# One kernel for four graph layers: gathers of destination offsets moved, one-hots shared between two engines, block counts in quarters

**Trace summary.** How to read it: one execution, slowest core, us unless ns; L and a number is a source line. 1 busy time by engine, 2 the same in 40 slices (tenths; PEclk the granted TensorE clock), 3 DMA queues, 4 the chain that set the end, 5 groups by cost and what they waited for, 6 DMA issues and landing times. The chain is left out here.

```text
span 9458.0 us, 95018 instructions
## 1 busy us (share of the span) xinstructions
PE 4792.2 (51%) x22004; PEld 3037.4 (32%) x22011; DVE 5653.2 (60%) x9839; ACT 4180.8 (44%) x10474; POOL 5689.9 (60%) x5692
## 2 busy tenths in 40 slices
PE   6210036654333337777777777533335777743333
PEld 3210035543222223344343432222223444422222
DVE  6210088334999979999999974444447898920000
ACT  0760001333333326777777763333323777743332
POOL 3777700001777747777777750477774777757775
PEclk5555578777555557888888885555557999965655
DMA  1020000988777741111111116766662333320102
GB/s 34 4 36 6 4 18 17 294 287 277 244 243 244 244 119 20 21 20 21 20 21 20 21 19 231 219 175 171 173 161 81 107 108 107 107 25 14 14 14 12
DMA packets 344351, 939.23 MB, mean 99 GB/s; under 512 B 158215, under 2 KB 193247, under 8 KB 331252
## 3 DMA queue, kind: packets, MB, share of 16 engines
q0 software_dynamic: 260032, 608.93, 25.2%
q1 hardware_dynamic: 84232, 329.44, 11.0%
HBM read 647.58 MB, written 290.39 MB: 99 GB/s over the span
## 5 line engine op out<-in xcount | busy, mean ns | idle before, releaser
L793 POOL DMA_INDIRECT work<-z_tab,idxz x1632 | 1680.9, 1030 | 1908.1 <-SPq L784 1409.7
L745 PE MATMUL ps<-work 128*128 128x391 bf16 x9792 | 1921.0, 358 | 818.7 <-ACT work L708 692.0
L828 PE MATMUL ps<-work 128*64 128x125 f32 (+2 forms) x4896 | 1106.7, 415 | 2133.1 <-DVE work L1067 1460.6
L803 ACT ACTIVATE work<-iota_n,recs 128x125 bf16<-128x125 f32 x2448 | 753.0, 387 | 2100.0 <-PE ps L828 2047.9
L828 PEld LDWEIGHTS ps<-work 128*64 128x64 f32 (+2 forms) x4896 | 860.9, 190 | 2380.4 <-issue 2296.5
L745 PEld LDWEIGHTS ps<-work 128*128 128x128 bf16 x9792 | 1001.9, 105 | 1745.0 <-ACT work L708 757.2
L708 ACT ACTIVATE work<-work 128x96 bf16<-128x96 bf16 x4488 | 1211.6, 360 | 118.3 <-DVE work L673 115.0
L1060 DVE TENSOR_TENSOR work<-work,basis 128x512 f32<-128x512 f32 x1224 | 772.4, 693 | 719.3 <-DMA work<-z_tab,idxz 717.4
L643 POOL DMA_INDIRECT work<-zl_tab,idx x816 | 856.3, 1049 | 374.5 <-issue 263.2
L294 POOL DMA_INDIRECT rec_tab<-basis,idx x782 | 790.2, 1011 | 350.8 <-issue 246.5
L643 POOL DMA_INDIRECT work<-h_tab,idx x816 | 776.7, 952 | 349.4 <-issue 248.4
(11 more groups left out here) (300 smaller groups left out, 6897.4 us busy)
## 6 DMA issues: line engine op xcount, KB each, us to landing
z_tab<-work SPq DMA_DIRECT2D x100, 1680.0 KB
z_tab<-work SPq DMA_DIRECT2D x100, 700.0 KB
work<-z_tab,idxz POOLq DMA_INDIRECT x1632, 3.9
work<-ew_tab SPq DMA_DIRECT2D x102, 256.0 KB
z_tab<-work SPq DMA_DIRECT2D x100, 195.0 KB
work<-h_tab,idx POOLq DMA_INDIRECT x816
work<-t_tab,idx POOLq DMA_INDIRECT x816, 2.4
work<-zl_tab,idx POOLq DMA_INDIRECT x816, 2.9
```

The source lines that it names most:

```text
L745: mm = pe.matmul(ps[:, 2 * u + h, 0:HW], w, ohr[:, x, k, h * HW:(h + 1) * HW], start=False, stop=False, skip_group_check=True)
L793: gp.indirect_dma_start(rows[:, x, k, :], None, table, bass.IndirectOffsetOnAxis(ap=idx[:, g * G + k:g * G + k + 1], axis=0)).then_inc(s[f ...
L803: o = a.activation(square[:, x, k, :], iota_n[:, :], ACT.Square, bias=srcl[:, bass.ds(g * G + k, 1)], scale=-1.0)
L828: mm = pe.matmul(flat[0:F, bass.ds(to[k], P)], out_of(x, k), local[:, x, k, :], start=False, stop=False, skip_group_check=True)
```

**Old kernel.**

| what | value |
|---|---|
| time, median of 3 (range) | 9464.26 us (9463.66 to 9482.48) |
| the profiled execution | 9459.75 us, span 9458.0 us |
| TensorE busy | 4792.2 us, 51% |
| VectorE busy | 5653.2 us, 60% |
| ScalarE busy | 4180.8 us, 44% |
| GpSimd busy | 5689.9 us, 60% |

**Task.**

```python
h = elu(spline_conv(ones, row, col, basis, idx, stn1_w, stn1_b))
h = elu(spline_conv(h, row, col, basis, idx, stn2_w, stn2_b))
h = elu(h @ stn3_w + stn3_b)
t = h @ stn4_w + stn4_b                                # [3125, 3]
new_pseudo = jnp.clip(pseudo + t[col] - t[row], 0.0, 1.0)
basis2, idx2 = spline_basis(new_pseudo)
return spline_conv(x, row, col, basis2, idx2, conv_w, conv_b)
```

**Change tried.** Three things change. First, the threshold table of the block counts and its one-hots are computed in four quarters of 196 tiles, and TensorE starts on a quarter when it is ready. Second, in the first spline pass ScalarE makes the one-hots of four of each eight tiles, with a square and a relu, and VectorE those of the other four. Third, the destination offsets are not gathered in `e0` for all eight tiles of a group: six gathers for each group stay there (612 in all), and 204 are made by GpSimd in the block of the table `z3`. They land in free columns of `basis`. The addition to the positions, the clip and the spline weights leave `e0` and the node stage, and stand in a block of their own between the table `z3` and `e3`.

```diff
             def _(pe):
-                pe.wait_ge(s["counted"], 1)
                 for k in range(NB):
+                    if k % 2 == 0:
+                        pe.wait_ge(s["counted"], k // 2 + 1)
...
-                done(v.tensor_tensor(reached[:, :, 0:NT], bc(rec[:, :, 0:1], [EP, T, NT]), bc(steps[:, None, :], [EP, T, NT]), ALU.is_ge))
-                v.tensor_tensor(onehot, reached[:, :, 0:NT], reached[:, :, 1:NT + 1], ALU.subtract).then_inc(s["counted"], 1)
+                for few in range(NB // 2):
+                    here = slice(2 * LB * few, 2 * LB * (few + 1))
+                    done(v.tensor_tensor(reached[:, here, 0:NT], bc(rec[:, here, 0:1], [EP, 2 * LB, NT]), bc(steps[:, None, :], [EP, 2 * LB, NT]),
+                                         ALU.is_ge))
+                    v.tensor_tensor(onehot[:, here], reached[:, here, 0:NT], reached[:, here, 1:NT + 1], ALU.subtract).then_inc(s["counted"], 1)
                 done(v.tensor_reduce(idxz[:, 0:T].bitcast(F32), reached[:, :, 0:NT], AX.X, ALU.add))
                 done(v.tensor_scalar(blocks, idxz[:, 0:T].bitcast(F32), -float(P), float(P), ALU.mult, ALU.add))
                 done(v.tensor_tensor(rec[:, :, 1], rec[:, :, 0], blocks, ALU.add))
-                v.wait_ge(s["counted"], 2)
+                v.wait_ge(s["counted"], NB // 2 + 1)
...
+                        if "gp_more" in env:
+                            env["gp_more"](gp, g)
...
+            @block.scalar
+            def _(a):
+                with a.Fori(0, PAIRS1) as i:
+                    for x in range(2):
+                        a.wait_ge(s[f"scattered{x}"], i + 1)
+                        for k in range(DV, D1):
+                            o = a.activation(square[:, x, k - DV, :], iota_n[:, :], ACT.Square,
+                                             bias=srcl[:, bass.ds((2 * i + x) * D1 + k, 1)], scale=-1.0)
+                        o.then_inc(s["squared"], 1)
+                        a.wait_ge(s["squared"], 2 * i + (x + 1))
+                        a.activation(local[:, x, DV:D1], square[:, x], ACT.Relu, bias=1.0, scale=-1.0).then_inc(s[f"onehot{x}"], 1)
 
...
-                        v.tensor_tensor(local[:, x], bc(iota_n[:, None, :], [EP, D1, P]),
-                                        bc(srcl[:, here][:, :, None], [EP, D1, P]), ALU.is_equal).then_inc(s[f"onehot{x}"], 1)
+                        v.tensor_tensor(local[:, x, 0:DV], bc(iota_n[:, None, :], [EP, DV, P]),
+                                        bc(srcl[:, bass.ds((2 * i + x) * D1, DV)][:, :, None], [EP, DV, P]), ALU.is_equal)
...
-                        pe.wait_ge(s[f"onehot{x}"], i + 1)
                         pe.wait_ge(s[f"message{x}"], i + 1)
                         for k in range(D1):
+                            if k == DV:
+                                pe.wait_ge(s[f"onehot{x}"], i + 1)
...
+                if more_gp:
+                    @block.gpsimd
+                    def _(gp):
+                        more_gp(gp)
...
+        EARLY = 6
+        SPLIT = EARLY * (TE // G0)
+        t_early, t_late = sem("t_early"), sem("t_late")
+
+        def gather_t(gp, tiles, landed):
+
+            for t in tiles:
+                gp.indirect_dma_start(t_dst[:, t, :], None, t_tab, bass.IndirectOffsetOnAxis(ap=idx1d[:, t:t + 1], axis=0)
+                                      ).then_inc(landed, 16)
...
-                done(v.tensor_tensor(a3, a3, env["rows"]["t"][:, x], ALU.add))
                 v.tensor_tensor(a3, a3, rows[:, :, 32:35], ALU.subtract)
                 v.tensor_tensor(env["msg"][:, x, :, 8:32].rearrange("p g (u o) -> p g u o", o=3), c1, c3, ALU.add
                                 ).then_inc(s[f"message{x}"], 1)
...
-        edge_phase("e0", G0, 4, 6, (("h", h0_tab, idx1s[:, :], 1, C + 3), ("t", t_tab, idx1d[:, :], 1, 3)),
+            env.update(sp=sp_prog, a_first=hidden, v_begin=v_begin, pe_first=radial, message=message,
+                       gp_more=lambda gp, g: gather_t(gp, range(EARLY * g, EARLY * g + EARLY), t_early))
+
+        edge_phase("e0", G0, 4, 6, (("h", h0_tab, idx1s[:, :], 1, C + 3),),
                    32, dst_q, dst_r, layer0)
...
-                v.tensor_scalar(att3, att3, 0.0, 1.0, ALU.max, ALU.min).then_inc(s["spline"], 1)
-                v.wait_ge(s["spline"], 1)
-                spline_weights(v, s["spline"], 1, att3, False, spline_tmp)
                 v.wait_ge(s["features"], 1)
                 copy_features(v, nodeT)
-        table_block("z3", 32, z3_tab)
+        table_block("z3", 32, z3_tab, more_gp=lambda gp: gather_t(gp, range(SPLIT, TE), t_late))
+        at[0] = 0
+        spline_tmp = (carve(EP, [TE, 3]), carve(EP, [TE, 3]), carve(EP, [TE, 3, 2]), carve(EP, [TE, 2, 2]), carve(EP, [TE]))
+        with nc.Block() as block:
+            moved = sem("n3_moved")
+
+            @block.vector
+            def _(v):
+                v.wait_ge(t_early, 16 * SPLIT)
+                v.wait_ge(t_late, 16 * (TE - SPLIT))
+                v.tensor_tensor(att3, att3, t_dst, ALU.add).then_inc(moved, 1)
+                v.wait_ge(moved, 1)
+                v.tensor_scalar(att3, att3, 0.0, 1.0, ALU.max, ALU.min).then_inc(moved, 1)
+                v.wait_ge(moved, 2)
+                spline_weights(v, moved, 2, att3, False, spline_tmp)
         local_phase("e3", 8, z3_tab, idxz, 7 * 64, 32, spline_conv)
```

More of the change, by code:

```diff
@@ L101, in build @@
         unit = basis[:, 0:TE * 5].rearrange("p (t k) -> p t k", k=5)
+        t_dst = basis[:, TE * 5:TE * 8].rearrange("p (t k) -> p t k", k=3)
         basis8 = basis[:, 0:TE * 8].rearrange("p (t k) -> p t k", k=8)
@@ L924, in build @@
         bask2 = carve(EP, [2, D1, 25])
+        DV = D1 // 2
+        square = carve(EP, [2, D1 - DV, P], BF16)
         assert at[0] <= TE * 9
@@ L1072, in build, with table_block @@
                                                "placed_v", "stored0", "stored1", "stored2", "stored3")}
-        def table_block(name, F, z_tab, more_v=None):
+        def table_block(name, F, z_tab, more_v=None, more_gp=None):
             halves = F == 64
@@ L1376, in message @@
                 n = [0]
-                per = 7
+                per = 6
                 def done(ins):
@@ L1420, in message @@
                 a3 = att3[:, bass.ds(g * G, G), :]
-                v.wait_ge(s[f"t{x}"], 16 * G * i + 16 * G)
-                done(v.tensor_tensor(a3, a3, env["rows"]["t"][:, x], ALU.add))
                 v.tensor_tensor(a3, a3, rows[:, :, 32:35], ALU.subtract)
@@ L1426, in message @@
                 assert n[0] == per
-            env.update(sp=sp_prog, a_first=hidden, v_begin=v_begin, pe_first=radial, message=message)
-        edge_phase("e0", G0, 4, 6, (("h", h0_tab, idx1s[:, :], 1, C + 3), ("t", t_tab, idx1d[:, :], 1, 3)),
+            env.update(sp=sp_prog, a_first=hidden, v_begin=v_begin, pe_first=radial, message=message,
+                       gp_more=lambda gp, g: gather_t(gp, range(EARLY * g, EARLY * g + EARLY), t_early))
+        edge_phase("e0", G0, 4, 6, (("h", h0_tab, idx1s[:, :], 1, C + 3),),
                    32, dst_q, dst_r, layer0)
@@ L1435, in build @@
         wst = carve(128, [2, KN * 32], BF16)
-        spline_tmp = (carve(EP, [TE, 3]), carve(EP, [TE, 3]), carve(EP, [TE, 3, 2]), carve(EP, [TE, 2, 2]), carve(EP, [TE]))
         with nc.Block() as block:
             vec_norm, sca_norm = layer_norm(1)
-            s = {k: sem("n0_" + k) for k in ("sum", "turned", "features", "spline")}
+            s = {k: sem("n0_" + k) for k in ("sum", "turned", "features")}
             @block.sync
```

**Outcome.** Run time stayed within half a per cent, down by 0.33%.

| what | before | after |
|---|---|---|
| median (range), 8 runs each | 9459.16 us (9443.13 to 9482.48) | 9424.69 us (9409.75 to 9442.48) |
| ratio of after to before, 95% interval | | 0.9967 (0.9953 to 0.9980) |
| span of the profiled execution | 9458.0 us | 9408.0 us |
| VectorE busy | 5653.2 us | 5586.9 us |
| ScalarE busy | 4180.8 us | 4370.3 us |

What follows compares the result with a forecast made beforehand. Each part was taken to act in a stage with its own limit: TensorE, VectorE, or GpSimd's gathers with VectorE. Terms -17, -30, -32, +12 and +15 sum to -52 us, giving 9412 us, between 9375 and 9442 us.

Steps and rivals of the forecast that it cites:

- Block counts: In the block counts, TensorE's matmuls start on the first quarter and VectorE's 17.62 us wait goes: -17 us.
- First spline pass: In the first spline pass, half the one-hot work goes to ScalarE, but TensorE leaves only about 0.3 us a group: -30 us.
- e0: In stage e0, two fewer gathers and no add let VectorE use about 0.3 of 0.96 us idle a group: -32 us.
- Late gathers under the table z3: In the table z3, 204 late gathers need 261 us, the stage has 265 and nearly holds them: +12 us.
- The add and the spline weights in a block of their own: Between z3 and e3: norm transposes no longer hidden under spline weights, one more block to enter, one more add: +15 us.
- The rival: In z3, late gathers queue behind stores, 2.6 us each; stage 530 us, total about 9665; slower by over 0.2%: chance 0.04.

**Why the prediction was right in the total and wrong in a part.**

The measured 9424.69 us lies in the forecast range of 9375 to 9442 us and on the forecast side, but the gain is 31 us (34.5 between the medians) and not 52. The main cause of the gain is the first two parts of the change: with the block counts in quarters and the shared one-hots alone the kernel took 9409.36 us, ratio 0.9941. The third part takes some of it back: with the moved gathers alone it took 9508.91 us, ratio 1.0041.

- **Block counts, forecast -17 us, the matmuls starting on the first quarter.** Right: the first spline pass starts 16.8 us earlier, and VectorE's wait of 17.62 us for TensorE's counts is gone.
- **First spline pass, forecast -30 us, as half the one-hots go to ScalarE and TensorE is next.** The mechanism was right, the size small: 0.37 us a group and 37.7 us in all. The floor that was set, 2.02 us of TensorE and 0.3 us of release for each group, was too high. TensorE runs two groups back to back and pauses 0.50 us for both, so a pair takes 4.49 us, 2.25 a group instead of 2.32, which over 102 groups is the missing 8 us.
- **e0, forecast -32 us.** This step failed: e0, the stage that gathers for layer 0 and makes its messages, got 8.7 us shorter, and 6.0 us with the moved gathers alone. That GpSimd's 16 gathers were a limit was right. That VectorE, without two of them and one add, could win 0.3 of its 0.96 us of idle time a group was not: of that time only 0.2 us a group (11.6 us in 1200) was a wait for another engine. The other limit was a loop over three engines: from VectorE's residual over ScalarE's one-hots and placements and TensorE's scatter and radial product to VectorE's next message and residual, 40.6 us for two groups, or 20.3 against the gathers' 20.5. The proof is in pairs. Taking about 0.86 us a group out of ScalarE's work in that loop gave 7.8 us on the kernel before, where GpSimd still made its gathers without a pause, and 21.2 us on the kernel after, where VectorE's own instructions were then next. Without the two gathers a group GpSimd waited 3.0 us a group for VectorE, and VectorE's waits for TensorE in 1200 us rose from 11.6 to 25.9 us. Even the removed add came back as a wait.
- **Late gathers under the table z3, forecast +12 us.** Right in direction, mis-sized: from z3's first store to its last copy it took 276.5 instead of 255.5 us, +21.0 us. The forecast looked at whether the gathers fit in by their pace, and they did; the last was issued at 5862.5 us and the copies went on to 5900. What cost time was not the gathers' end but what they did to the stores. Before, TensorE was the limit of z3, 255.06 us busy of 256 at a granted clock of 0.50 (1.2 GHz), and the stores kept just ahead. With the gathers, the engines that copy TensorE's results waited 82 and 68 times for a store to free its buffer, where before in this stretch they never did, and TensorE's same 256 us of work took 277. With no late gather and all else as in the change, the stretch was 255.6 us. The Trainium skill ("DMA: Bandwidth & Descriptors", Queues, rings and completion order) states that each DMA engine takes turns between the queues that have work, a packet at a time; the trace agrees in that the stores' share of the DMA engines' time fell from 88.6 to 84.8% as the gathers took 6.8%. That sharing the DMA engines is what slowed the stores is read from these shares and not shown by a run of its own.
- **The add and the spline weights in a block of their own, forecast +15 us.** It cost 8.9 us: the time from e0's end to z3's first store fell from 78.4 to 53.0 us, and that from z3's last copy to e3 rose from 7.2 to 41.5. The 8.9 us contain the new add (2.71 us) and a wait of 4.50 us for the transposes, which were hidden under the spline weights before.
- **The rival** of late gathers queued behind the stores at 2.6 us each, for a time of 9665 us, did not come: the 204 gathers began within 266 us, 1.31 us apart.

So the third part, the moved gathers, was forecast to give 5 us net and cost 21 in the changed stages of the kernel after (-8.7 + 21.0 + 8.9), 26 us worse; the first spline pass gave 8 us more than forecast. Together the changed stages gained 33 us instead of 52. That the time still fell into the range, 22 to 89 us under the 9464 us it set out from, is owed in part to these errors offsetting each other: that the third part pays was wrong. Open is why the stages with unchanged code wander by 20 to 30 us between runs (in e3 the difference is the time of GpSimd's gather instructions, 833.2 us in one run and 862.4 in another), and with that some 14 us of the moved gathers' cost.

The two traces as wholes mislead by 17 us here. Only stage marks in several traces show which part of a difference belongs to the change.

**What to carry to other kernels.**

When an engine in a stage never waits, relieving it is worth only the distance to the next limit, and that may be a loop through several engines in which each is idle part of the time. An engine's idle share is no reserve either: count only the part of it that is a wait for another engine. Follow one buffer round such a loop in the timeline and divide by the groups it spans before counting on another engine's idle time; if two limits are close, relieving one gives little until the other is relieved too (8.7 and 7.8 us alone, 29.9 together). Work moved "under" another stage must fit in more than time: if the host stage's stores only just keep up, a little small traffic turns into waits.

**What the runs showed of the hardware.**

The late gathers moved few bytes and took much DMA time. DMA queues of before, 5740 to 5980 us, and of after, 5623 to 5862 us (queue: packets, MB, share of the 16 engines' time):

```profile
q1 hardware_dynamic: 14149, 73.51, 88.6%
...
q1 hardware_dynamic: 13073, 67.98, 84.8%
q0 software_dynamic: 5778, 0.29, 6.8%
```

The gathers' queue in after has 0.4% of the bytes and 7% of the packets' time, about 19 times the stores' time for a byte (6.8 / 0.29 against 84.8 / 67.98). The Trainium skill ("Perfetto Trace Analysis", DMA Optimizations) says that transfers under 2 KB have a significant overhead each; these rows of 12 bytes agree.

An issue of a gather on GpSimd took 0.94 us as a rule, with or without the stores beside it, but two of the late ones took 3.96 and 3.78 us, at 5599 and 5606 us and so ahead of z3's first store at 5623; with the moved gathers alone it was again the third and the sixth gather of the block, with 3.95 and 3.77 us. No run says why.

The pace of e3, which gathers through the same code in each kernel, differed from run to run. Windows of e3 in the kernel before and in the one with all gathers early (window, length, busy of TensorE, its weight loads, VectorE, ScalarE, GpSimd, then granted clock, DMA share, GB/s):

```profile
5995.00:7188.00 1193.00, 400.05 (x1748) 296.18 (x1749) 553.39 (x791) 355.92 (x921) 833.24 (x816) 0.57 0.58 160
...
5943.00:7165.00 1222.00, 399.85 (x1750) 295.99 (x1750) 553.06 (x791) 355.81 (x921) 862.41 (x816) 0.57 0.57 156
```

The stage took 1192.7 and 1221.9 us, 29.2 apart, and the 816 gather instructions kept GpSimd busy for 833.2 and 862.4 us, 29.2 apart too; the other engines' work did not change. The stage of 1202.6 us, in the kernel with counts and one-hots only, had 842.0 us of them. So the wander of e3 lies in how long GpSimd's gather instructions take, 1021 to 1057 ns each on average. No run here says why they take longer.
